# Attention rounds in another order, and row maxima turned on another engine

**Trace summary.** How to read it: one execution, slowest core, us unless ns; L and a number is a source line. 1 busy time by engine, 2 the same in 40 slices (tenths; PEclk the granted TensorE clock), 3 DMA queues, 4 the chain that set the end, 5 groups by cost and what they waited for, 6 DMA issues and landing times. The chain is left out here.

```text
span 4890.3 us, 91809 instructions
## 1 busy us (share of the span) xinstructions
PE 4610.1 (94%) x28700; PEld 2956.1 (60%) x28700; DVE 2993.7 (61%) x4126; ACT 2484.4 (51%) x4895; POOL 1869.2 (38%) x1752
## 2 busy tenths in 40 slices
PE   7999959999999999999999999988999999999898
PEld 5777744444444444444444444437999999999743
DVE  4555557666565666666666666635666666666565
ACT  2222213555455555555555545555666666666511
POOL 2333332455344544454445534551111111111254
PEclk9999977999999999999999999998999999999999
DMA  4555562322332133313332233106777777777698
GB/s 176 184 183 183 184 187 66 86 63 72 83 90 72 53 92 83 84 54 79 88 81 64 68 86 87 43 27 230 234 237 234 237 233 237 234 233 239 233 327 290
DMA packets 350303, 711.02 MB, mean 145 GB/s; under 512 B 21840, under 2 KB 54736, under 8 KB 343632
## 3 DMA queue, kind: packets, MB, share of 16 engines
q1 hardware_dynamic: 277696, 530.23, 37.2%
q0 software_dynamic: 26880, 88.10, 5.2%
q10 hardware_dynamic: 45456, 89.14, 4.9%
HBM read 495.05 MB, written 210.76 MB: 144 GB/s over the span
## 5 line engine op out<-in xcount | busy, mean ns | idle before, releaser
L1013 ACT ACTIVATE attend_probsT<-attend_t_psum 128x512 f32<-128x512 f32 (+3 forms) x2560 | 1303.2, 534 | 1126.5 <-PE attend_t_psum L1096 1056.6
L964 DVE TENSOR_REDUCE attend_piece_max<-attend_s_psum 128x2 f32<-128x1024 f32 (+3 forms) x1280 | 1333.4, 1056 | 860.0 <-PE attend_s_psum L1054 854.4
L909 POOL TENSOR_TENSOR attend_prob_pairs<-attend_probsT 128x512 f32<-128x512 f32 x768 | 959.4, 1278 | 548.5 <-ACT attend_probsT L1013 548.5
L1096 PE MATMUL attend_t_psum<-attend_operands_q_rows,attend_operands_k_rows 99*128 99x512 f32 (+3 forms) x2560 | 1097.8, 430 | 8.9 <-ACT attend_probsT L1013 6.2
L1054 PE MATMUL attend_s_psum<-attend_operands_k_rows,attend_operands_q_rows 96*128 96x512 f32 (+3 forms) x2560 | 1063.6, 419 | 11.6 <-issue 10.4
L1219 DVE TENSOR_TENSOR experts_weights_part<-experts_raw,experts_weights_part 128x512 fp32r<-128x512 f32 x876 | 629.7, 751 | 159.5 <-ACT experts_weights_part L1214 142.5
L1096 PEld LDWEIGHTS attend_t_psum<-attend_operands_q_rows,attend_operands_k_rows 99*128 99x128 f32 x2560 | 507.8, 199 | 336.4 <-ACT attend_probsT L1013 247.2
L1241 POOL TENSOR_TENSOR experts_hidden_part<-experts_hidden,experts_hidden_part 128x256 fp32r<-128x256 f32 x288 | 235.3, 817 | 1075.0 <-ACT experts_hidden_part L1283 1075.0
L1106 PE MATMUL attend_o_psum<-attend_probsT,attend_operands_v_blocks 128*32 128x512 f32 (+3 forms) x5120 | 620.2, 557 | 0.1
L1054 PEld LDWEIGHTS attend_s_psum<-attend_operands_k_rows,attend_operands_q_rows 96*128 96x128 f32 x2560 | 519.0, 204 | 138.0 <-DVE attend_piece_max L964 69.6
L1214 ACT ACTIVATE experts_weights_part<-experts_raw 128x512 fp32r<-128x512 f32 x876 | 506.0, 618 | 22.4 <-DMA experts_raw<-in_wg 21.3
(11 more groups left out here) (137 smaller groups left out, 4438.0 us busy)
## 6 DMA issues: line engine op xcount, KB each, us to landing
experts_raw<-in_wg SPq DMA_DIRECT2D x73, 1024.0 KB, 5.2
experts_raw<-in_wu SPq DMA_DIRECT2D x73, 1024.0 KB, 5.2
experts_raw<-in_wd SPq DMA_DIRECT2D x73, 1024.0 KB, 6.2
attend_operands_k_rows<-kT_parts SPq DMA_DIRECT2D x48, 1024.0 KB, 12.2
attend_operands_q_rows<-qT_parts SPq DMA_DIRECT2D x192, 256.0 KB, 4.8
experts_x_rows<-sorted_rows SPq DMA_DIRECT2D x73, 512.0 KB, 7.3
expert_rows<-experts_y_rows ACTq DMA_DIRECT2D x72, 512.0 KB, 7.6
qT_parts<-project_rotated_part SPq DMA_DIRECT2D x128, 256.0 KB
```

Source lines behind the costliest of these rows:

```text
L909: nc.gpsimd.tensor_tensor(pair[:, mine % AR, :], pt[:, a % PR, :], pt[:, b % PR, :], ALU.add)\
L964: nc.vector.tensor_reduce(mx[:, s, 2 * hp:2 * hp + 2, t, piece], s_ps[n % SU][:, :, 0:w], AX, ALU.max).then_inc(s_used, 1)
L1013: nc.scalar.activation(pt[:, i % PR, 0:w], t_ps[i % TR][:, 0:w], ACT.Exp, scale=SCALE)\
L1096: nc.tensor.matmul(dst[:, 0:CH - off], kt[par][0:KM, k, kb * P:(kb + 1) * P], qt[c][0:KM, k, off:CH], start=not diag, stop=True, skip_grou ...
```

**Starting point.**

| | us |
|---|---|
| median of 3 runs | 4902.7 (4892.77 to 4903.26) |
| the profiled execution | 4892.39 |
| its span | 4890.3 |
| TensorE busy in the span | 4610.1 (94%) |
| VectorE, ScalarE, GpSimd busy | 2993.7, 2484.4, 1869.2 |
| attention from 820 to 3300: span | 2480.00 |
| TensorE, VectorE, ScalarE, GpSimd busy there | 2381.82, 1571.56, 1362.59, 1217.85 |

**Reference program.**

```python
xn = _layernorm(x)                                  # x: 4 x 2048 x 512
q, k, v = split(xn @ W_qkv.T)                       # 16 heads of 32
q, k = rope(q), rope(k)
scores = einsum('bhqd,bhkd->bhqk', q, k) / sqrt(32)
attn = softmax(where(causal, scores, -inf))
s = (attn @ v) @ W_out.T
g = silu(moe(xn))                                   # 8 experts, the best 2 for each token
out = x + s * g
```

**Modification.**

1. A round is now T T S S S S T T, then V and Z as before.
2. The maxima are no longer turned by TensorE. VectorE splits them into two parts (three before), of the fp32r type, and turns them in 32x32 blocks with one transpose. M, its PSUM use and ScalarE's copy go. Eight transfers of 128-byte pieces put two rows (three before) into the query operand; the T matmul's contraction falls from 99 rows to 98.
3. The four inversions of a chunk's sums stand in four rounds, one in each, behind the round's S; the product and the store that follow come two rounds later.
4. The loops of the engines are made by `nc.Fori(..., hint_back_edge=True)`, which names the branch target.

```diff
-KM = KQ + 3
+KM = KQ + 2
+ORDER = "TTSSSSTT"
...
-            for h in range(QUAD):
-                put(r, h, "T", r, h)
-                put(r - AHEAD, h, "S", 2 * r + h // 2, h % 2)
+            for x, kind in enumerate(ORDER):
+                h = ORDER[:x].count(kind)
+                if kind == "T":
+                    put(r, x / 2, "T", r, h)
+                else:
+                    put(r - AHEAD, x / 2, "S", 2 * r + h // 2, h % 2)
...
-            put(done, 3.5, "M", c)
...
-            for k, (r, slot) in enumerate(((1, 3.5), (2, 1.5), (2, 3.5), (3, 1.5))):
+            for k, (r, slot) in enumerate(((1, 3.55), (2, 3.55), (3, 3.55), (4, 3.55))):
                 put(end + r, slot, "R", c, k)
-            put(end + 3, 3.7, "O", c)
-            put(end + 3, 3.8, "U", c)
+            put(end + 5, 3.7, "O", c)
+            put(end + 5, 3.8, "U", c)
...
-            with engine.Fori(1, NIT - 1) as i:
+            with nc.Fori(1, NIT - 1, engines=bass.OrderedEngineSet([engine.engine]), hint_back_edge=True) as i:
...
-                    for part in range(3):
-                        sp.dma_start(qt[n][KQ + part:KQ + part + 1, :, :].bitcast(f32),
-                                     mrow[n % 2][part * QUAD:(part + 1) * QUAD, :].bitcast(f32))\
-                          .then_inc(m_in[n % 2], 16)
+                    rows = TPC * QUAD
+                    for g in range(P // DH):
+                        for part in range(2):
+                            src = mrow[g * DH + part * rows:g * DH + (part + 1) * rows, n % 2, :]
+                            sp.dma_start(qt[n][KQ + part:KQ + part + 1, :, :].bitcast(f32)
+                                         .rearrange("p h (t g q) -> p (h t) g q", g=P // DH, q=DH)[:, :, g, :],
+                                         src).then_inc(m_in[n % 2], 16)
...
+                        nc.vector.tensor_scalar(high, top, -1.0, None, ALU.mult).then_inc(m_hi, 1)
                         dve.wait_ge(m_hi, done)
+                        nc.vector.scalar_tensor_tensor(out=low, in0=top, scalar=-1.0, in1=high.bitcast(f32),
+                                                       op0=ALU.mult, op1=ALU.subtract).then_inc(m_lo, 1)
+
+                        reached(dve, m_in[s], (own * 2 + c // 2) * 128)
+                        dve.wait_ge(m_lo, done)
+                        nc.vector.transpose(mrow[:, s, :], mneg[:, s, :, :, :].bitcast(f32)
+                                            .rearrange("p j h t -> p (j h t)")).then_inc(m_turned, 1)
...
-                        nc.scalar.activation(mrow[n % 2][:, :], t_ps[(i + 1) % TR][0:3 * QUAD, :], ACT.Copy)\
-                            .then_inc(m_used, 1)
...
-                        for t in range(TPC):
-                            last = nc.tensor.matmul(t_ps[(i + 1) % TR][:, t * P:(t + 1) * P], mneg[n % 2][:, t, :],
-                                                    idb[:, :], start=True, stop=True)
-                        last.then_inc(m_full, 1)
```

More of the change, by code:

```diff
@@ L710, in pair_of @@
         return self.pairs.index(("pair", c, kb // 2)) if kb < TPC * c else None
[L712 to L716, removed]
 class AttentionOperands:
@@ L809, in attend @@
         m4 = sb("row_max", [P, 2, QUAD, TPC], f32)
-        rest = sb("max_rest", [P, 2, QUAD, TPC], f32)
-        mneg = [sb(f"neg_max_parts{n}", [P, TPC, P], bf16) for n in range(2)]
-        mrow = [sb(f"neg_max_rows{n}", [3 * QUAD, CH], f32r) for n in range(2)]
+        mneg = sb("neg_max_parts", [P, 2, 2, QUAD, TPC], f32r)
+        mrow = sb("neg_max_turned", [P, 2, DH], f32)
         xrow = sb("xn_tile", [P, D], f32)
@@ L820, in attend @@
         o_ps, z_ps = ps("o_psum"), ps("z_psum")
-        started, set_up = sem("started"), sem("set_up")
+        started = sem("started")
         s_full, s_used = sem("s_full"), sem("s_used")
         t_full, t_used = sem("t_full"), sem("t_used")
-        m_full, m_used = sem("max_turned"), sem("max_copied")
         m_in = [sem(f"max_rows_in{n}") for n in range(2)]
         v_done, z_done, paired = sem("v_done"), sem("z_done"), sem("paired")
-        m4_done, m_hi, m_rest, m_mid, m_done = (sem("row_max_done"), sem("neg_max_high"), sem("neg_max_rest"),
-                                                sem("neg_max_middle"), sem("neg_max_low"))
+        m4_done, m_hi, m_lo, m_turned = (sem("row_max_done"), sem("neg_max_high"), sem("neg_max_low"),
+                                         sem("neg_max_turned"))
         o_cp, z_cp, inverted, ot_done = sem("o_copied"), sem("z_copied"), sem("sums_inverted"), sem("attn_out_done")
@@ L857, in step @@
                 elif kind == "W":
-                    sp.wait_ge(m_used, it * CPB + n + 1)
+                    sp.wait_ge(m_turned, it * CPB + n + 1)
                     sp.sem_inc(moved_on, 1)
-                    for part in range(3):
-                        sp.dma_start(qt[n][KQ + part:KQ + part + 1, :, :].bitcast(f32),
-                                     mrow[n % 2][part * QUAD:(part + 1) * QUAD, :].bitcast(f32))\
-                          .then_inc(m_in[n % 2], 16)
+                    rows = TPC * QUAD
[5 more added lines that the diff above has]
+                                         src).then_inc(m_in[n % 2], 16)
                 elif kind == "U":
@@ L877, in _ @@
             run(0, 0, p.part((0, 1)))
-            with sp.Fori(0, NIT // 2 - 1) as i:
+            with nc.Fori(0, NIT // 2 - 1, engines=bass.OrderedEngineSet([sp.engine]), hint_back_edge=True) as i:
                 for half in range(2):
@@ L951, in _ @@
             dve.wait_ge(started, 1)
-            for n in range(2):
-                nc.vector.memset(mneg[n][:, :, :], 0.0).then_inc(set_up, 1)
-            dve.wait_ge(set_up, 2)
             def run(it, part):
@@ L972, in run @@
                             .then_inc(m4_done, 1)
-                        reached(dve, m_full, done - 2)
                         dve.wait_ge(m4_done, done)
-                        top, low = m4[:, s, :, :], rest[:, s, :, :]
-                        parts = [mneg[s][:, :, j * QUAD:(j + 1) * QUAD].rearrange("p t h -> p h t") for j in range(3)]
-                        nc.vector.tensor_scalar(parts[0], top, -1.0, None, ALU.mult).then_inc(m_hi, 1)
+                        top = m4[:, s, :, :]
+                        high, low = mneg[:, s, 0, :, :], mneg[:, s, 1, :, :]
+                        nc.vector.tensor_scalar(high, top, -1.0, None, ALU.mult).then_inc(m_hi, 1)
                         dve.wait_ge(m_hi, done)
[L980 to L985, removed]
+                        nc.vector.scalar_tensor_tensor(out=low, in0=top, scalar=-1.0, in1=high.bitcast(f32),
[4 more added lines that the diff above has]
+                                            .rearrange("p j h t -> p (j h t)")).then_inc(m_turned, 1)
                     elif kind == "R":
@@ L1037, in _ @@
             pe.wait_ge(o.cst_in, 3 * 16 + UP)
-            pe.wait_ge(set_up, 2)
             def scores(own, par, loads, n, k):
@@ L1058, in scores @@
                     last.then_inc(s_full, 1)
-            lead = sum(item[0] == "M" for item in p.part((1,)))
             def run(it, turns, half, part):
@@ L1080, in run @@
                         if (kb, k) == (0, 0):
[L1081 to L1085, removed]
+                            pe.wait_ge(m_in[c % 2], (own * 2 + c // 2 + 1) * 128)
                         reached(pe, t_used, own * NTB + i - TR + 1)
-                        if isinstance(own, int) and own == 0 and i < TR:
-                            pe.wait_ge(m_used, lead)
                         off = off_of(n)
@@ L1132, in _ @@
             run(0, 0, 0, p.part((0, 1)))
-            with pe.Fori(0, NIT // 2 - 1) as i:
+            with nc.Fori(0, NIT // 2 - 1, engines=bass.OrderedEngineSet([pe.engine]), hint_back_edge=True) as i:
                 run(2 * i + 1, i, 1, p.body)
```

**Effect.** Faster: a run takes 4.7% less time than it did.

The changed kernel took 4668.74 us (median) against 4897.74 us before: a ratio of 0.9528, 95% interval 0.9507 to 0.9548, or some 231 us. One of the changed kernel's four runs took 5408.01 us at a granted clock of 0.74 in place of 0.98, and the ratio leaves it out. The profiled execution took 4669.09 us, its span is 4667.4 us. The whole gain lies in the attention stage: from the first V matmul of its first round to that of its last, the trace has 2508.4 us before and 2275.2 us after.

A forecast was written before the change was run, and what follows sets the result against it. The prediction took TensorE to bound the attention stage. It summed 90 us (order), 68 us (maxima) and 20 us (loops) to 178 us saved, so 4725 us, between 4645 and 4805.

The forecast's parts named there:

- The order: Attention stage: a round's last T meets a tile that isn't free; 0.2 us from 28 of 40 rounds, 90 us saved.
- The maxima: Attention stage: TensorE's turning matmuls (26.1 us) and the idle time before them (42.2 us) both go; 68 us saved.
- The loops: Loop turns: waits put down to issue cost 19.8 and 10.4 us; a named target ends most, 20 us saved.
- The spread inversions: Inversions of the sums: spreading them moves VectorE's work only and saves nothing.
- The way to the other side: Eight transfers land late, holding each of 64 chunks' first T, 4 us each: about 4980 us; chance of slower 0.06.

**Why the prediction came out as it did.**

The prediction said 4725 us, a gain of 178 us in three terms; the kernel took 4668.74 us against 4897.74, a gain of 229. TensorE did bound the stage, and no new wait of any size turned up, but two terms were too small, and one step was wrong.

The cause of the outcome is that TensorE no longer stands still in the attention stage: over the same 2210 us of the stage it is busy for 99.8% in place of 96%, and its clock, which stood at 1.2 GHz for 153.6 us of the first 15 of 16 iterations, does not fall in them after. Three parts, with a fourth as a helper, bring that about. With the maxima turned by VectorE and nothing else changed, the kernel took 0.9808 of the time before (94 us); with everything but the new order 0.9705 against the whole change's 0.9528, so the order adds 87 us; with everything but the named branch targets 0.9615, so they are worth 43 us; with the inversions, and the product and store behind them, put back alone 0.9585, 28 us. These add to 252 us, more than the whole, in part since the inversions count for little in the old order. In a chain from before, the maxima give 94, the loops with the inversions 50 and the order 87: 231 us.

- **The order, predicted 90 us.** The prediction said that with T and S by turns the last T of a wide round (T of 512 columns) meets a tile that its exp still holds. The mechanism was right, though it is the third T and not the last: with two T tiles, it meets a tile whose exp has not ended. (The 534 ns that the prediction took for an exp are a mean over four widths; a 512-wide one takes 0.60 us.) With every exp cut to its first 256 columns the old order was as fast as the new (4671.77 against 4680.98 us), and of the 4.3 us by which their undisturbed iterations had differed 0.8 were left. The size was right partly by luck. Undisturbed, without a turn of TensorE's loop or a clock fall, an iteration gained 4.3 us (146.3 to 142.0), which is 69 us in 16: 0.2 us or more in 13 of the 40 rounds and 0.1 to 0.2 us in nine, not 0.2 us in 28. The other part came at the loop turns, where the run with the old order still lost 2.1 us a branch and some clock; the prediction named nothing there.
- **The maxima, predicted 68 us, measured 94.** The prediction counted the turning matmuls and the waits before them. Those it had about right: an undisturbed iteration fell by 3.9 us, 62 us in 16. It left out what follows a long wait: behind M, the matmuls that turned the maxima, TensorE's clock fell to 0.50, and a V of 1.06 us took 1.94. Time at the lower clock fell from 153.6 to 75.1 us when the maxima moved; half of that difference, 39 us, is the estimated gain.
- **The loops, predicted 20 us, measured 43.** The 30.2 us that the prediction read as waits for issue cover part of the price. A branch of TensorE's loop took 3.44 to 4.35 us before, with an empty engine behind it, and 0.45 to 0.48 us after. Again the clock fell behind it: with plain loops put back alone, 68.3 us of the stage ran at the lower clock. The turns of the other engines cost too: in that run, at a turn where TensorE did not branch, ScalarE stood for 2.77 us ahead of its next exp and TensorE waited 1.00 us for it; seven such rounds were longer by 9 us in all. The Trainium skill, Runtime: NRT & Kernel Launch, section Instruction fetch mechanics, says that a taken branch whose target isn't in the current window has to fetch it before execution goes on. The branches of 4 us agree. With the target named ahead, most of that was gone.
- **The spread inversions, predicted as nothing.** That step was wrong. Put back alone they cost 28 us, as four S in a row need both S pairs at once and an inversion of 0.94 us between the maxima holds one: TensorE's waits for VectorE rose from 4.1 to 26.8 us.
- **The way to the other side, eight late transfers,** did not come: they land 1.7 us after issue, and TensorE waits for none.

So the sum fell short by 51 us, a large part of it for one reason: it priced a standstill of TensorE by its length, and the clock that fell behind the standstill had a price of its own. In the first 15 iterations of before, 153.6 us ran at 1.2 GHz, which cost some 77 us by the estimate of one half; after, none.

Open is why a loop with a named target sometimes still takes 2.3 to 2.7 us: in the run with the old order all six turns of TensorE did, with short exps one of six in the old order and three of six in the new. The order alone doesn't decide it.

**What to carry to other kernels.**

Where TensorE is bound and its clock is not at 1.00 throughout, look at what it waited for just ahead of each fall, and price such a wait with the slow stretch behind it. With a ring of two tiles, issue both, then other work as long as their two consumers take, then the next two; and look at what the other work's own ring now needs at once. Long unrolled loop bodies can pay at the turn, here on TensorE in the branch and on ScalarE in the first operation behind it: name the branch target, and look at the length of the branch, and at the start of what follows, to see whether it helped.

**What the runs showed of the hardware.**

Small VectorE operations were held by GpSimd. The cast to bf16 of 16 columns (128x16) took 0.208 us (median) in 48 chunks of before, and 1.18 us in 16, all of which, and none of the 48, began while GpSimd was adding two 128x512 tiles; the subtraction behind it took 0.23 us in 47 and 1.21 us in 17, and again the 17, and none of the 47, began during an add. The held ones end 0.07 and 0.09 us after an add ends. In 14 of the 47 an add began 0.06 us after the subtraction did, and these were not held. The changed kernel's transpose is not held, though 16 of its 64 began during an add:

```profile
L980 DVE STREAM_TRANSPOSE attend_neg_max_turned<-attend_neg_max_parts x64: 211/211/214, 744.1 to 2992.1; 128x32 f32<-128x32 f32 x64
```

(That is minimum, median and maximum in ns.) Its two split operations, 0.18 us each, never began during an add, so whether they could be held stays open. The Trainium skill, SBUF — State Buffer, section Who interferes with whom, says that a cast can take the pair of ports that VectorE shares with GpSimd, that an operation with two SBUF inputs contends with GpSimd's reads, and that the loser waits for the whole instruction. The ends at the add's end agree. That the ports are the cause was not tried apart.

The other surprise is the clock: behind 1.7 to 2.7 us without a matmul, it stood at 0.50 from about M on for 3.4 us (once 6.8) in 15 of the 16 iterations of before.
